# Attention without a mask: probability groups of four heads weighted whole in every second period outside periods 5 to 8, and the output turned behind the tiles of period 4

**Trace summary.** The page is one execution under the profiler, slowest core; times in us unless marked ns, Lnnn a source line. Parts: engine busy times, 40 slices in busy tenths (PEclk is TensorE's granted clock), DMA queues, the critical chain, the costliest instruction groups (busy, mean ns, idle before and its releaser), DMA issues. The chain is left out here.

```text
span 1902.9 us, 40850 instructions
## 1 busy us (share of the span) xinstructions
PE 1716.3 (90%) x15061; PEld 893.5 (47%) x15061; DVE 1392.1 (73%) x3096; ACT 1149.7 (60%) x2320; POOL 627.7 (33%) x937
## 2 busy tenths in 40 slices
PE   5689999999999988799569999999999999988895
PEld 2356666666666556576322222222223233365662
DVE  6666766767778847742579999999988999667431
ACT  3436666666666654232337999999988888742231
POOL 2312212221212237687440000001510244167783
PEclk9779999999999989988778999999999999898887
DMA  5642752741663016232230000000020100053334
GB/s 169 171 72 44 130 111 49 128 95 30 119 118 80 2 40 141 34 64 38 66 146 8 30 21 19 19 25 29 19 63 19 30 19 3 13 156 36 62 44 83
DMA packets 108007, 120.97 MB, mean 64 GB/s; under 512 B 14360, under 2 KB 72960, under 8 KB 107808
## 3 DMA queue, kind: packets, MB, share of 16 engines
q1 hardware_dynamic: 82784, 100.16, 22.5%
q0 software_dynamic: 24192, 17.38, 6.8%
q10 hardware_dynamic: 832, 0.81, 0.2%
HBM read 81.71 MB, written 35.65 MB: 62 GB/s over the span
## 5 line engine op out<-in xcount | busy, mean ns | idle before, releaser
L1291 DVE TENSOR_REDUCE mx<-wide 128x2 f32<-128x1024 f32 x512 | 594.1, 1218 | 29.2 <-PE wide L1185 25.2
L1334 ACT ACTIVATE pT<-bank 128x512 f32<-128x512 f32 x1024 | 555.4, 596 | 86.8 <-PE bank L1178 74.4
L909 ACT ACTIVATE pT<-bank 128x512 f32<-128x512 f32 (+3 forms) x768 | 344.1, 490 | 249.0 <-PE bank L753 239.6
L1178 PE MATMUL bank<-q_st,k_st 51*128 51x512 bf16 x1024 | 330.4, 392 | 15.0 <-ACT pT L1334 2.7
L1185 PE MATMUL wide<-k_st,q_st 48*128 48x512 bf16 x1024 | 323.7, 398 | 16.8 <-DVE mx L1291 13.6
L1194 PE MATMUL bank<-pT,vst 128*32 128x256 f32 x4096 | 333.0, 398 | 0.1
L869 DVE TENSOR_REDUCE mx<-wide 128x1 f32<-128x640 f32 (+3 forms) x256 | 256.6, 1021 | 98.4 <-PE wide L768 86.7
L753 PE MATMUL bank<-q_st,k_st 122*128 122x512 f32 (+3 forms) x768 | 297.8, 398 | 6.5 <-ACT pT L909 4.6
L760 PE MATMUL wide<-k_st,q_st 120*128 120x512 f32 (+3 forms) x768 | 271.0, 370 | 14.4 <-PEq L357 5.9
L2064 POOL DMA_INDIRECT acc_rows<-yg,idx x128 | 201.9, 1577 | 71.5 <-DVE yg L2303 36.2
L1178 PEld LDWEIGHTS bank<-q_st,k_st 51*128 51x128 bf16 x1024 | 76.9, 94 | 254.8 <-ACT pT L1334 199.4
(11 more groups left out here) (357 smaller groups left out, 2059.8 us busy)
## 6 DMA issues: line engine op xcount, KB each, us to landing
q_st<-rope_split SPq DMA_DIRECT2D x60, 256.0 KB
k_st<-rope_split SPq DMA_DIRECT2D x60, 256.0 KB
qk_split<-parts SPq DMA_DIRECT2D x8, 1024.0 KB
q_st<-qk_split SPq DMA_DIRECT2D x96, 64.0 KB
k_st<-qk_split SPq DMA_DIRECT2D x96, 64.0 KB
qk_parts<-parts SPq DMA_DIRECT2D x8, 768.0 KB, 4.6
acc_rows<-x_sb SPq DMA_DIRECT2D x4, 1024.0 KB, 9.1
x_sb<-acc_rows SPq DMA_DIRECT2D x8, 512.0 KB, 4.0
```

What stands on the lines that cost most here:

```text
L909: e.activation(pT[:, u % NPB, q0:HALF], bank[place_of[u]][:, q0:HALF], ACT.Exp, scale=scale).then_inc(s_p, 1)
L1178: e.matmul(bank[place_of[u]][:, :], k_st[at][64 * r:64 * r + KROW, jj, kc * P:(kc + 1) * P], q_st[at][64 * r:64 * r + KROW, jj, J * HALF:( ...
L1291: e.tensor_reduce(mx[G % 2][:, kh, pair:GH:2, c], wide[w % 2][:, :].rearrange("p (r k) -> p r k", r=2), AX.X, ALU.max).then_inc(s_sf, 1)
L1334: e.activation(pT[:, u % NPB, :], bank[place_of[u]][:, :], ACT.Exp, scale=scale).then_inc(s_p, 1)
```

**Old kernel.**

- Median of 3 runs: 1904.59 us (1901.23 to 1904.63)
- Profiled execution's own time: 1904.66 us
- Span of the profile: 1902.9 us
- TensorE busy: 1716.3 us (90%)
- VectorE busy: 1392.1 us (73%)
- ScalarE busy: 1149.7 us (60%)
- VectorE's row maxima (L1291), 512 of them: 594.1 us busy, 29.2 us idle before them
- ScalarE's exponentials (L1334), 1024 of them: 555.4 us busy, 86.8 us idle before them
- `weigh` (L1194), 4096 products: 333.0 us busy

**Task.**

```python
def _L0_attn_b_ref(x, Wq, Wk, Wv):
    N, S, D = x.shape                      # 4, 1024, 128
    H = 16; hd = D // H                    # 16 heads of 8
    q = (x @ Wq.T).reshape(N, S, H, hd).transpose(0, 2, 1, 3)
    k = (x @ Wk.T).reshape(N, S, H, hd).transpose(0, 2, 1, 3)
    v = (x @ Wv.T).reshape(N, S, H, hd).transpose(0, 2, 1, 3)
    energy = jnp.einsum('nhqd,nhkd->nhqk', q, k)
    attn = jax.nn.softmax(energy / jnp.sqrt(jnp.float32(hd)), axis=3)
    out = jnp.einsum('nhql,nhld->nhqd', attn, v)
    return out.transpose(0, 2, 1, 3).reshape(N, S, D)
...
x = x + _L0_attn_b_ref(_layernorm(x, axis=-1), Wq, Wk, Wv)
```

**Change tried.** Outside periods 5 to 8 of a half, a quad is weighted whole (eight products) in the odd period in which its first half was weighted, and the even period that follows has no `weigh`. In periods 5 to 8 the halves stay in two periods. `turn_out` moves behind the score tiles of period 4, and period 5 gets the order of period 4: the wide tile first. No operation is added, dropped or resized.

```diff
                         tiles, scores = 0 <= t < LAST, w < LAST
                         ended = ends_half(t, 4)
-                        scores_first = scores and t >= NP and t % NP in (4,)
+                        scores_first = scores and t >= NP and t % NP in (4, 5)
                         if t - 3 in step_at:
...
                             score(w, 1)
                             score(w, 0)
-                        if ended is not None:
+                        if ended is not None and not tiles:
                             turn_out(ended)
                         if tiles:
...
                         if scores and not scores_first:
                             score(w, 0)
+                        if ended is not None and tiles:
+                            turn_out(ended)
                         if 0 <= t - 3 < LAST:
...
                             if half == 0:
                                 e.wait_ge(s_p, PRIME + (quad + 1) * GH)
-                            weigh(quad, half)
+                            if t % NP not in range(5, 9):
+                                if half == 0:
+                                    weigh(quad, 0)
+                                    weigh(quad, 1)
+                            else:
+                                weigh(quad, half)
```

**Estimate beforehand.** The prediction took VectorE to bound the stage. From 1904.6 us it took 16 us for VectorE's late starts after period 4 and added 5 us for late tiles, giving 1893.6; it predicted 1893.5 us, range 1884 to 1905.

**After the run.** The edit cost 1.5% of the run time.

| | before | after |
|---|---|---|
| Median, us | 1903.44 (8 runs, 1901.23 to 1907.48) | 1929.75 (7 runs, 1928.03 to 1941.70) |
| Profiled execution, us | 1904.66 | 1943.84 |
| VectorE idle before its row maxima, us | 29.2 | 47.7 |
| ScalarE idle before its exponentials, us | 86.8 | 115.0 |

The changed kernel is slower: ratio 1.0146, 95% interval [1.0125, 1.0167]. The medians lie 26 us apart; by the ratio it is 28 us.

What follows compares the result with a forecast made beforehand.

Steps and rivals of the forecast that it cites:

- who bounded the kernel before: In the stage, VectorE bounds: row maxima follow each other at 1.149 us, with only 5.8 us idle before them in 200 us.
- the longer block "just fits" into two periods: Long periods: some 1.5 us between score tiles; VectorE's two wide tiles give a pair 2.30 us for this and the next delivery.
- 5 us for occasional late tiles: Whole weighting's longer block: 5 us of the gain counted as lost to tiles that come late occasionally.
- The length of the block: From the weighting's start to the next score tile: 0.57 us before, estimated about 1.0 us with a whole quad.
- 16 us from the reorderings at period 4: VectorE's late start after period 4 should vanish: about 0.5 us in each of 32 halves, 16 us gained.
- The way named for the other side: Six long periods of a half: wide or score tile 0.15 us late, 29 us lost, about 1917 us; chance of slower 0.20.

**Why the prediction was wrong.**

The forecast was 1893.5 us, faster; measured was 1929.75 us against 1903.44, slower by 1.46% [1.25%, 1.67%].

**Main cause.** Weighting a group of four heads in one block of 1.00 us, where half a group took 0.57 us, closes a loop through ScalarE and the few banks of the score tiles (three, in some periods two). The exponential starts 0.43 us after its score tile; its end 0.65 us later frees the bank for the score tile ahead of the block; the block begins 0.32 us behind that; the next tile comes 1.00 us after. That is 2.40 us for two periods, against 2.30 us of VectorE, which had set the pace. ScalarE is neither full nor idle for long in it (it waits 0.33 us a round), TensorE is ready, and each waits for the other in turn. With the whole weighting as the only change the kernel took 1961.72 us, ratio 1.0305. With each exponential cut to half its columns, all else of the changed kernel in place, it took 1894.83 us, and a half went from 20.70 us to 19.38. With each row maximum cut in half instead, which takes 42% off the time of VectorE's row maxima (353.1 us instead of 609.4), it took 1931.99 us, the rounds stayed at 2.40 us and a half at 20.70 us. So the loop runs through ScalarE and not through VectorE. The five rounds of a half take 2.89, 2.56, 2.40, 2.40 and 2.89 us, 13.14 us in all where it had been 11.81; the round of 2.40 us is the shortest, and most of the loss lies in the longer ones, where by the kernel's placing score tiles have two banks or ScalarE also copies the output (0.60 us). The kernel with halved row maxima kept all five rounds, the one with halved exponentials had none above 2.46 us. With 0.23 us won in the other six periods, a half lost 1.10 us, and the stage about 33 us up to its last two halves.

**Right: who bounded the kernel before.** VectorE's maxima follow each other in 1.149 us, and only about 6 us in 200 us were idle. (The quotient 17.24 / 15 counts the last maximum's full length; from start to start it is (17.24 - 1.22) / 14 = 1.144 us, which changes nothing here.) That also meant that there was little to win and that anything slower than 2.30 us for two periods would set a new pace.

**The failed step: that the longer block "just fits" into two periods, with 5 us for occasional late tiles.** The length of the block was estimated well (1.0 us; measured 1.00). But its room was judged by VectorE's two wide tiles alone. The same sum along ScalarE's path comes out at 2.40 us, and its other terms stood in the trace of before, around the exponential that starts at 1305.23: 0.43 us from score tile to exponential, 0.65 us from exponential to the tile that takes its bank, 0.32 us from the period's second score tile to the weighting.

```profile
1304.80 0.39 PE L1178 MATMUL bank<-q_st,k_st 51*128 51x512 bf16 x2
...
1305.88 0.39 PE L1178 MATMUL bank<-q_st,k_st 51*128 51x512 bf16 x1
...
1306.37 0.39 PE L1178 MATMUL bank<-q_st,k_st 51*128 51x512 bf16 x1
...
1306.69 0.64 PE L1194 MATMUL bank<-pT,vst 128*32 128x256 f32 x8
```

With the short block the loop is, by estimate, 0.43 + 0.65 + 0.32 + 0.57 = 1.97 us and hidden; with the long one it isn't. The longer rounds of 2.56 and 2.89 us weren't thought of at all. A loss priced at 5 us was about 58 us with the whole weighting alone.

**Also failed: 16 us from the reorderings at period 4.** The 0.52 us of VectorE behind each turn does vanish with the change. But with the turn behind the tiles as the only change the kernel took 1902.39 us against 1902.63: VectorE's gap fell to 0.32 us, and the next fifteen maxima took 17.48 us instead of 17.24. With the wide tile first in period 5 as well, it took 1910.04 us, ratio 1.0040: score tiles then stand behind a product that waits for VectorE, ScalarE starves 0.97 us instead of 0.81, and VectorE's gap comes back one tile later. An idle row marks where a slack shows, and to reorder round it moved it. Only beside the whole weighting did the reorderings pay: a half took 20.70 us with them and 21.37 without, about 20 us over the stage (the medians, 1929.75 and 1961.72 us, differ by more, as the granted clocks of their executions differ). A block of 1.00 us followed by the turn, both ahead of period 4's score tiles, starved ScalarE for 1.24 us.

**The way named for the other side was close.** The forecast had as its rival a late wide or score tile in each of the six long periods of a half, 0.15 us each, 1917 us in all, with a chance of 0.20. Late score tiles in the long periods are what happened, but it named no loop through ScalarE, and 0.9 us a half was too little: 1.33 us were lost in the ten periods with the whole weightings. It should have had the larger chance, as the sum along ScalarE's path could have been made from rows of the trace.

The Trainium skill, on its page "Perfetto Trace Analysis", section "Identifying Performance Opportunities", says that a gap that repeats on the engine that should be saturated can mean too little SBUF or PSUM for the next tile. The trace agrees as far as it goes: on VectorE, which should be saturated, nine row maxima in a row take 11.09 us where it can do them in 10.38, and in the same rounds the score tile ahead of the block waits 0.29 us for ScalarE to give a PSUM bank back. No run here had more banks, so that side wasn't tried. The same section advises to optimize the engine with the highest occupancy first. This case differs: VectorE's row maxima were busier than ScalarE's exponentials (609.4 us against 548.3), yet halving them left the time of the changed kernel where it was, and halving the exponentials took 35 us off.

**What stays open.** A kernel with the same eight products in the period, but cut in two around its second score tile, took 1966.30 us. It split the wide tile's two products and made a loop of 2.63 us through VectorE, so that it doesn't separate the length of the block from its place. How much of the longer rounds is due to the missing third bank and how much to ScalarE's copy wasn't tried, nor were halved exponentials in the kernel before. Why a half of the kernel before takes 19.6 us with either place of the turn, when VectorE's own work in it is about 19.1, wasn't settled.

**What to carry to other kernels.**

When work is merged into a longer block on an in-order engine, add up, for each consumer that it feeds, the round from that consumer's end through the freed buffer, the block and the next delivery, and compare it with the pace of the bounding engine; slack of one consumer says nothing of another. An engine with idle time can be the one in the loop: halve each engine's work in turn, and the one that moves the time is in it. An idle gap on the bounding engine is a gain only if the slack isn't given back in the following operations, so compare the length of a whole round, from one marker to the next.

**What the runs showed of the hardware.**

The four side-by-side weighting products of half a group, with the way back to score products, take 0.57 us from start to start, and the whole group's 1.00 us: the second half adds only 0.43 us, so the way back to score products costs about 0.14 us here, an estimate from these two distances. Merging saves TensorE that time, but it bought nothing. TensorE's busy share fell from 90% to 88% mainly because the span grew: its busy time went only from 1716.3 to 1713.1 us. An exponential over 256 columns has a mean duration of 387 ns and one over 512 of 599 ns, so half the columns take 65% of the time; a row maximum over half the columns took 692 ns instead of 1221. The last two halves of the stage took 42.1, 45.3 and 55.1 us in three profiled executions at mean granted clocks of 0.96, 0.80 and 0.61 there (the 42.1 us with cut row maxima, of which almost none fall in this stretch).
